# Two token tiles for each weight tile, in three projections of a macaron block

### What is the reference?

```python
def _L0_attn_ref(hidden_states, in_proj_w, conv_w, conv_b, ln_g, ln_b,
                 fc_w, fc_b, cproj_w, cproj_b, out_w):
    p = hidden_states @ in_proj_w.T              # 1024 -> 2 * 2048
    h, gate = (p[..., :I], p[..., I:])
    gate = silu(gate)
    conv = ...                                   # 4 taps, 8 groups of 256 channels
    h = (conv + conv_b) * gate
    residual = h
    hn = _layernorm(h, ln_g, ln_b)
    m = silu(hn @ fc_w.T + fc_b) @ cproj_w.T + cproj_b   # 2048 -> 1024 -> 2048
    h = m + residual
    return h @ out_w.T                           # 2048 -> 1024

x = x + 0.5 * ffn(_layernorm(x))
x = x + attn(_layernorm(x))
x = x + 0.5 * ffn(_layernorm(x))
```

### What does the change do?

In fc, cproj and out the loop over the two tiles moves inside the loop over `k`: two banks are taken at the start, and every weight tile is followed by a matmul of tile 0 and one of tile 1. The evictions of both tiles, and all that hangs on them, come after the last matmul of both. The numbers of matmuls and weight loads stay as they are. fc and cproj (cproj alike, with 8 weight tiles and `m1` as the input):

```diff
-                        for (tcol, w) in OWN_TILES:
-                            t0o = tcol - HALO
-                            bi = nb()
-                            bk = banks[bi]
-                            E.w_wait("t", bk)
-                            for k in range(16):
-                                E.wait("t", "vc", hn_ready[k])
-                                ii = t.matmul(pt[bi][:, :w],
+                        fcb_banks = [nb(), None]
+                        fcb_banks[1] = nb(held=(fcb_banks[0],))
+                        for bi in fcb_banks:
+                            E.w_wait("t", banks[bi])
+                        for k in range(16):
+                            E.wait("t", "vc", hn_ready[k])
+                            for si5, (tcol, w) in enumerate(OWN_TILES):
+                                t0o = tcol - HALO
+                                ii = t.matmul(pt[fcb_banks[si5]][:, :w],
                                               ws_tile(ci, "fc", ("fc", m % 2, k)),
                                               hn[:, k * HT + t0o:k * HT + t0o + w],
                                               start=(k == 0), stop=(k == 15))
...
+                                if k == 15:
+                                    cnt = E.inc("t", ii)
+                                    E.note_w("t", banks[fcb_banks[si5]], cnt)
+                        E.note_r("t", B_hn, E.cnt["tc"])
+                        for si5, (tcol, w) in enumerate(OWN_TILES):
+                            t0o = tcol - HALO
+                            bk = banks[fcb_banks[si5]]
                             E.r_wait("s", bk)
```

The out projection; `flush3()` stays in the loop of the evictions:

```diff
                     for si, (tcol, w) in enumerate(OWN_TILES):
-                        t0o = tcol - HALO
                         bi = mm_banks[si][m % 2]
-                        bk = banks[bi]
-                        E.w_wait("t", bk)
-                        for k in range(16):
-                            E.r_wait("t", B_h)
+                        E.w_wait("t", banks[bi])
+                    for k in range(16):
+                        E.r_wait("t", B_h)
+                        for si, (tcol, w) in enumerate(OWN_TILES):
+                            t0o = tcol - HALO
+                            bi = mm_banks[si][m % 2]
                             ii = t.matmul(pt[bi][:, :w],
                                           ws_tile(ci, "ow", ("ow", m % 2, k)),
                                           h[:, k * HT + t0o:k * HT + t0o + w],
                                           start=(k == 0), stop=(k == 15))
-                        cnt = E.inc("t", ii)
-                        E.note_w("t", bk, cnt)
-                        E.note_r("t", B_h, cnt)
+                            if k == 15:
+                                cnt = E.inc("t", ii)
+                                E.note_w("t", banks[bi], cnt)
+                    E.note_r("t", B_h, E.cnt["tc"])
+                    for si, (tcol, w) in enumerate(OWN_TILES):
+                        t0o = tcol - HALO
+                        bi = mm_banks[si][m % 2]
+                        bk = banks[bi]
                         flush3()
                         base = m * HT + t0o
                         E.r_wait("v", bk)
```

More of the change, by code:

```diff
@@ L989, in build_nc @@
                                               start=(k == 0), stop=(k == 15))
-                            cnt = E.inc("t", ii)
-                            E.note_w("t", bk, cnt)
-                            E.note_r("t", B_hn, cnt)
+                                if k == 15:
[5 more added lines that the diff above has]
+                            bk = banks[fcb_banks[si5]]
                             E.r_wait("s", bk)
@@ L997, in build_nc @@
                                 m1[:, m * HT + t0o:m * HT + t0o + w],
-                                pt[bi][:, :w], AF.Silu,
+                                pt[fcb_banks[si5]][:, :w], AF.Silu,
                                 bias=fcb[:, m:m + 1], scale=1.0))
@@ L1008, in build_nc @@
                             ws_ensure(ci)
-                        for (tcol, w) in OWN_TILES:
-                            t0o = tcol - HALO
-                            bi = nb()
-                            bk = banks[bi]
-                            E.w_wait("t", bk)
-                            for k in range(8):
-                                E.r_wait("t", B_m1)
-                                ii = t.matmul(pt[bi][:, :w],
+                        cpb = [nb(), None]
+                        cpb[1] = nb(held=(cpb[0],))
+                        for bi in cpb:
+                            E.w_wait("t", banks[bi])
+                        for k in range(8):
+                            E.r_wait("t", B_m1)
+                            for si5, (tcol, w) in enumerate(OWN_TILES):
+                                t0o = tcol - HALO
+                                ii = t.matmul(pt[cpb[si5]][:, :w],
                                               ws_tile(ci, "cp", ("cp", m % 4, k)),
@@ L1019, in build_nc @@
                                               start=(k == 0), stop=(k == 7))
-                            cnt = E.inc("t", ii)
-                            E.note_w("t", bk, cnt)
-                            E.note_r("t", B_m1, cnt)
+                                if k == 7:
+                                    cnt = E.inc("t", ii)
+                                    E.note_w("t", banks[cpb[si5]], cnt)
+                        E.note_r("t", B_m1, E.cnt["tc"])
+                        for si5, (tcol, w) in enumerate(OWN_TILES):
+                            t0o = tcol - HALO
+                            bk = banks[cpb[si5]]
                             base = m * HT + t0o
@@ L1027, in build_nc @@
                             c2 = E.inc("v", v.scalar_tensor_tensor(
-                                h[:, base:base + w], pt[bi][:, :w],
+                                h[:, base:base + w], pt[cpb[si5]][:, :w],
                                 ccol("cproj_b", m, 1), h[:, base:base + w],
```

### Where does the old version spend its time?

One profiled execution on the slowest core, in us unless ns is written; L12 is line 12 of the kernel. 1 busy time (PEld: TensorE's weight loads), 2 busy tenths in 40 slices (PEclk: granted clock), 3 DMA queues, 4 the chain that ended last, 5 costly groups with the idle time before them and its releaser, 6 DMA issues.

```text
span 1586.0 us, 15172 instructions; the slowest of 8 cores (1580.7 to 1586.0 us)
## 1 busy us (share of the span) xinstructions
PE 1146.0 (72%) x5480; PEld 471.8 (30%) x5480; DVE 486.2 (31%) x606; ACT 429.1 (27%) x776; POOL 23.2 (1%) x47
## 2 busy tenths in 40 slices
PE   0348744999963999948754877379999189996675
PEld 0023211344420444313321322134443034432232
DVE  0162244111248023251126322421122811424311
ACT  0235522122221100124545543212212111011454
POOL 0000000000000000000000000000000000000000
PEclk9969986999985999979976998689999589998898
DMA  9700000244230344370110000023341113430011
GB/s 143 179 1 1 1 1 0 45 75 73 47 53 1 54 80 80 53 183 7 53 54 1 1 0 0 1 40 60 61 80 31 23 34 73 80 70 10 0 54 54
DMA packets 14296, 73.65 MB, mean 46 GB/s; under 512 B 2576, under 2 KB 2576, under 8 KB 8720
## 3 DMA queue, kind: packets, MB, share of 16 engines
q0 software_dynamic: 6208, 55.58, 20.0%
q1 hardware_dynamic: 8016, 17.10, 3.1%
HBM read 119.86 MB, written 8.39 MB: 81 GB/s over the span
## 4 chain that ended last, share of the span: by engine, by line
PE 64%; DVE 15%; ACT 9%; issue 6%; DMA 4%; another core or an unknown queue 1%; DVEq 0%; ACTq 0%; POOL 0%; SPq 0%; POOLq 0%
PE pb L779 8%; PE pb L516 8%; PE pb L1063 7%; PE pb L833 7%; PE pb L1016 7%; PE pb L810 7%; PE pb L986 7%; ACT h L507 6%; PE pb L498 5%; DVE varb L396 3%; DVE hn L947 3%; DMA wslot<-ip_blob 3%; DMA y<-outb 2%; PE pb L470 1%; DVE xcur_sb L665 1%
## 5 line engine op out<-in xcount | busy, mean ns | idle before, releaser
L507 ACT ACTIVATE h<-pb,consts_sb 128x512 bf16<-128x512 f32 (+1 forms) x320 | 164.9, 620 | 114.7 <-PE pb L498 114.6
L516 PE MATMUL pb<-h,ffn_sb 128*128 128x512 bf16 (+1 forms) x640 | 122.0, 344 | 58.5 <-ACT h L507 58.5
L986 PE MATMUL pb<-hn,wslot 128*128 128x512 bf16 x512 | 125.9, 398 | 51.4 <-DVE hn L947 50.3
L779 PE MATMUL pb<-xn,wslot 128*128 128x512 bf16 (+1 forms) x768 | 135.2, 324 | 34.6 <-DVE xn L749 34.6
L498 PE MATMUL pb<-h,ffn_sb 128*128 128x512 bf16 (+1 forms) x640 | 136.6, 347 | 18.9 <-ACT h L507 8.8
L850 DVE SCALAR_TENSOR_TENSOR h<-pb,consts_sb,gate 128x512 bf16<-128x512 f32 x64 | 48.0, 751 | 293.4 <-PE pb L833 293.4
L1063 PE MATMUL pb<-h,wslot 128*128 128x512 bf16 x512 | 115.7, 380 | 2.1 <-DVE h L1027 2.1
L833 PE MATMUL pb<-ph,wslot 128*128 128x512 bf16 x512 | 116.0, 379 | 0.0
L810 PE MATMUL pb<-xn,wslot 128*128 128x512 bf16 x512 | 115.7, 379 | 0.0
L791 ACT CAST ph<-pb 128x512 bf16<-128x512 f32 (+1 forms) x96 | 43.5, 453 | 262.3 <-PE pb L779 262.3
L1016 PE MATMUL pb<-m,wslot 128*128 128x512 bf16 x512 | 110.8, 379 | 1.9 <-ACT m L996 1.9
(11 more groups left out here) (89 smaller groups left out, 945.7 us busy)
## 6 DMA issues: line engine op xcount, KB each, us to landing
wslot<-ip_blob POOLq DMA_DIRECT2D x16, 1536.0 KB, 11.9
wslot<-fc_blob POOLq DMA_DIRECT2D x8, 1024.0 KB, 8.6
wslot<-cp_blob POOLq DMA_DIRECT2D x8, 1024.0 KB, 8.7
wslot<-ow_blob POOLq DMA_DIRECT2D x8, 1024.0 KB, 8.6
y<-outb SPq DMA_DIRECT2D x32, 256.0 KB, 2.1
ffn_sb<-ffn_blob POOLq DMA_DIRECT2D x1, 5120.0 KB, 36.9
xcur_sb<-x SPq DMA_DIRECT2D x1, 4224.0 KB, 22.0
xcur_sb<-x SPq DMA_DIRECT2D x2, 2048.0 KB, 63.1
```

Source lines behind the costliest of these rows:

```text
L507: c2 = E.inc("s", s.activation(Hqb[:, mq * 512:mq * 512 + w], pt[bi][:, :w], AF.Gelu_apprx_tanh, bias=ccol("b1", m), scale=1.0))
L516: ii = t.matmul(pt[u2[mu]][:, :w], fftile("U2", k, mu), Hqb[:, kq * 512:kq * 512 + w], start=(qq == 0 and kq == 0), stop=(qq == 3 and kq = ...
L779: ii = t.matmul(pt[bi][:, :w], ws_tile(ci, "ip", ("Wh", k, ml)), xn[:, k * TH + tcol:k * TH + tcol + w], start=(k == 0), stop=(k == 7))
L986: ii = t.matmul(pt[bi][:, :w], ws_tile(ci, "fc", ("fc", m % 2, k)), hn[:, k * HT + t0o:k * HT + t0o + w], start=(k == 0), stop=(k == 15))
```

### How fast was the old version?

| | |
|---|---|
| time, median of 2 runs | 1587.2 us (1586.88 to 1587.52) |
| the profiled execution's own time | 1587.02 us |
| its span on the slowest core (core 5) | 1586.0 us |
| spans of the 8 cores | 1580.7 to 1586.0 us |
| mean granted TensorE clock, core 5 | 0.889 |
| granted clock of core 5, 484 to 513 us (start of fc, half 0) | 0.50 |
| granted clock of core 5, 570 to 692 us (cproj and out, half 0) | 1.00 |
| TensorE matmuls busy | 1146.0 us (72%) |
| VectorE busy | 486.2 us (31%) |
| ScalarE busy | 429.1 us (27%) |
| fc matmuls (L986) | 512, 125.9 us, 51.4 us idle before them |
| cproj matmuls (L1016) | 512, 110.8 us, 1.9 us idle before them |
| out matmuls (L1063) | 512, 115.7 us, 2.1 us idle before them |

### Did it help?

New time over old: 1.0115, so slower.

The changed kernel takes 1605.24 us (median of 7 runs, 1601.69 to 1607.86) against 1586.87 us before (median of 6, 1584.87 to 1587.84). The ratio is 1.0115, with a 95% interval of 1.0100 to 1.0129: about 18.4 us slower.

What follows compares the result with a forecast made beforehand. The prediction took TensorE to bound the three changed stages, the fc, cproj and out projections of each half. Its terms, -8 + 22 + 2 = +16 us on 1587.2, gave 1603 us expected, range 1594 to 1611.

Steps and rivals of the forecast that it cites:

- the first term: First fc group: the second tile's 16 matmuls leave the path, once a half, -8 us in all.
- the second: Out projection: TensorE waits for add, cast and square before the statistics matmuls, +11 us a half, +22 in all.
- Paired matmuls on one weight save nothing by themselves: fc, cproj and out projections: using one weight twice in a row saves nothing in the steady state.
- The waits of the out projection: Out projection: eight waits a half for tile 0's add, cast and square, +1.3 us each, replacing two pairs of 0.53 us each.
- The end: End of the out projection: the last wait grows by about 1 to 2 us, tile 1's chain queuing behind tile 0's on VectorE.
- The two hand-overs: Two ends where the next stage needs both tiles: estimated 0.5 us longer each, +2 us in all, as two evictions coincide.
- The gain at the start of fc: First fc group: both tiles follow the hn chunks, taking 16 matmuls (about 4 us) off the path once a half, -8 us.
- a way to end at about 1586 us: fc's clock rises earlier with two matmuls per wait, and the statistics' waits cost half of what was read: about 1586 us.

### Why was the prediction right?

The forecast was 1603 us, 1594 to 1611, by a sum of -8 us (fc), +22 us (out projection) and +2 us (hand-overs, the time between the last matmul of one stage and the first of the next). Measured were 1605.24 us, +18.4 us. In the three changed stages the terms came out at -5.0, +20.76 and +2.06 us, +17.8 us in all: the mechanism was right, and an error of +3.0 us in the first term and one of -1.2 us in the second partly cancel.

**The main cause of the longer time is the lost distance between an eviction and the statistics matmuls that read it: +10.38 us in each half.** In the out projection the changed loop issues tile 0's two statistics matmuls right behind the last matmul of both tiles, with only the pair of the chunk before ahead of them, so TensorE stands still for the add, the cast and the square. The stage went from 66.45 to 76.83 us in each half. With one condition added that issues the statistics of both tiles once per output chunk, behind the next 32 matmuls, and everything else as changed, the stage took 65.82 us a half and the kernel 1587.47 us. With only the out projection changed the kernel took 1609.39 us, with only fc and cproj changed 1583.74 us.

**Paired matmuls on one weight save nothing by themselves: right.** The step was that the matmuls were already spaced 0.217 us apart with the weight loads under them. Afterwards 32 matmuls take 7.07 us as before. The Trainium skill, "TensorE: Matmul & The Clock Gate", section "Back-to-back issue gap", gives about 216 ns at full clock for the isolated gap of a matmul of 512 columns, and about 131 ns for a sustained stream of weight loads and matmuls. The trace has such a stream and agrees with the first figure, not with the second: 32 matmuls of fc, each with its weight load, take 6.90 us to behind the last, 216 ns each.

**The waits of the out projection: right in kind, and nearly in size.** Forecast were +1.3 us for each of eight chunks, read from the wait of 2.3 us at the end of the stage in the kernel before; measured 9.41 against 8.16 us for a chunk, +1.25. The end was forecast 1 to 2 us longer on top of the eight. Behind the last wide matmul it took 4.05 us in place of 2.30, +1.75, since VectorE's add for tile 1 stands behind its square for tile 0; but the eighth chunk's own wait lies in these 4.05 us. Beyond eight chunks of 1.25 us, 10.0 us, the stage grew by only 0.38. The forecast's parts add up to 11.4 to 12.4 us a half and were put down as 11: together forecast +22, measured 2 x 10.38 = +20.8 us.

**The two hand-overs: right.** TensorE's idle time from fc to cproj went from 0.93 to 1.35 us in half 0 and to 1.29 us in half 1, and from cproj to the out projection from 1.07 to 1.71 us in both: +1.06 and +1.00 us, where +1 a half was forecast.

**The gain at the start of fc was sized too high; this is the term that failed.** In the first fc group TensorE waits for VectorE's chunks of hn, and before the change tile 1's 16 matmuls ran alone behind the last chunk. The gain of moving them into the waits was put at 4 us a half, out of the 5.04 us that 17 matmuls took there. About 1.4 us of it is the price of the low clock after a stretch with waits, and that price falls on whatever comes next. Without the hand-over fc gave back 1.33 + 0.42 = 1.75 us in half 0 and 2.87 + 0.36 = 3.23 us in half 1, 5.0 us in place of 8. In half 1 that is the removed matmuls at full clock and no more (15 of 0.216 us, 3.24 us, since one of tile 1's 16 still stands behind the last chunk). In half 0 the clock rose later than before (0.67 in place of 0.82 on core 4 from 513 to 523 us), and the next 32 matmuls took 9.49 us. With extra matmuls that leave TensorE no idle time at the start, the clock rose within the stretch, the 32 took 7.07 us, and the path to cproj was 2.86 us shorter in half 0 and 1.38 us in half 1. The forecast had also named a way to end at about 1586 us, with fc's clock rising earlier under two matmuls per wait and waits of the statistics half as long. Neither came: the clock stayed at 0.50 through the stretch with waits, and the waits were as read.

**The stages behind were not in the sum.** The three stages changed add up to +17.8 us, but in the profiled executions core 4 went from 1582.8 to 1596.6 us, +13.8. From the end of the out projection of half 0 to fc of half 1 it became 2.9 us faster (555.28 to 552.36 us). 1.7 us of this is one group of 16 matmuls early in the feed-forward stage (L516), which ran partly at the low clock before and not after. The timeline of TensorE on core 4, the kernel before:

```profile
728.02 5.30 PE L516 MATMUL pb<-h,ffn_sb 128*128 128x512 bf16 x16 [1.72 <-ACT h L507]
```

and the changed kernel:

```profile
737.47 3.61 PE L516 MATMUL pb<-h,ffn_sb 128*128 128x512 bf16 x16 [1.72 <-ACT h L507]
```

All eight cores have this slow group in the kernel before and in the one with only the out projection changed; in the four kernels with fc paired no core has it in this place. So it goes with fc's order, but it is no steady gain: with only fc and cproj changed five of eight cores took 555.8 to 556.1 us for the stretch all the same. Over all runs the middle core went up by 17.5 us, close to the sum of the three stages; a sum of stages is left with an error of up to 4 us in a single execution here.

### What carries over to other kernels?

When two loops are fused so that one weight serves two tiles, look at what stood between each tile's eviction and the instruction on the same in-order engine that reads its result: the other tile's matmuls were the time in which the eviction was done. After the fusion, issue such deferred work behind the whole next group of matmuls, of all tiles, as the kernel with the statistics once per chunk does (65.82 in place of 76.83 us). And when matmuls are taken off the path behind a stretch with waits, price them at full clock: here the slow start was paid by the matmuls that came next.

### What did the runs show of the hardware that was not expected?

- The wait-bound stretch of fc kept a granted clock of 0.50 in both kernels, though the changed one had twice as many matmuls in it (28 in place of 14 in 24 us, core 4). With two extra matmuls for each chunk TensorE had no idle time at first, the clock rose to 1.00, and it stayed there for the rest of the stretch, though TensorE then waited 0.69 us in each 1.71 us. The Trainium skill says in "TensorE: Matmul & The Clock Gate", section "What's actually happening", that the throttled clock is the resting state and that activity releases it; this fits it.
- Statistics matmuls in one block of four cost less than in two blocks of two: a chunk took 7.97 us against 8.16 us, because each change between wide and statistics matmuls costs about 0.1 us: the first statistics matmul starts 0.32 us after the last wide one and the first wide one 0.31 us after the last statistics one, where others start 0.21 to 0.22 us apart.
- A drop of the clock for a few us costs about 1.7 us (5.30 in place of 3.61 us for 16 matmuls). It can hit one core alone, as core 3 at 904 us in the kernel with the statistics once per chunk (0.66), or all eight cores in the same place, as near 728 us in the kernel before (0.69 on core 4 from 727.5 to 733 us). What brings it about was not tested. Since the slowest of eight cores is the time, a 4.8 us gain of the middle core did not show in the time of that kernel (1587.47 against 1587.82 us).
